# A gated block on one core: the input term of later batches spread by DMA and ScalarE copies, drives in pairs, fourth convolution with the third, and a new order of steps

## The diff under test

- du of batches 2 to 4: delta and du lie side by side in one tile `steps_sb` and are moved together by DMA into `steps_d`, one half of the channels at a time; ScalarE then copies the half of du into `du_ps`. The matmuls with the unit matrix are left for batch 1 alone. `steps_d` holds one batch where `delta_d` held two.
- Drives are computed for two units in one VectorE instruction of 128 x 1024.
- The fourth batch's convolution runs beside the third's in another PSUM bank, and both silus follow under one load of the activation table.
- In the feed-forward matmuls the terms with `xnt_hi` come first, and only the third group of a tile's first step waits for `xnt_lo`.
- The context of batches 3 and 4 is loaded ahead of the feed-forward weights; every place in `PLACED` is new.

```diff
-AHEAD = ((1,), (1,), (1,), (1,), (1, 2), (2,), (), (1,))
...
-    ("bc", 1): dict(S=16.5), ("softplus", 1): dict(A=7.75, V=10.2, G=9.3), ("delta", 1): dict(G=10.85),
-    ("dup_delta", 1): dict(S=21.55), ("gate_in", 2): dict(A=17.4), ("conv", 3, 0): dict(T=28.55), ("gate_in", 3): dict(A=34.1),
-    ("spread", 2, 0): dict(T=29.12), ("spread", 2, 1): dict(T=37.4)
+    ("bc", 1): dict(S=18.85), ("softplus", 1): dict(A=4.25, V=6.35, G=6.15), ("delta", 1): dict(G=6.65),
+    ("dup_steps", 1, 0): dict(S=11.2), ("gate_in", 2): dict(A=14.07), ("conv", 3, 0): dict(T=11.42),
+    ("spread", 2, 0): dict(A=28.65), ("spread", 2, 1): dict(A=35.75)
...
-        elif kind in ("x_dbl", "step") or (kind == "conv" and s[2] == 0):
+        elif kind == "step":
             places = [(s[:2], 2)]
+        elif kind == "x_dbl" or (kind == "conv" and s[2] == 0):
+            places = [(s[:2], 0 if s[1] == B - 1 else 2)]
...
-                elif step[0] == "dup_delta":
-                    sp.wait_ge(delta_ready, C * (b + 1))
-                    if b > 2:
-                        sp.wait_ge(decay_ready, UNITS * (b - 1))
+                elif step[0] == "dup_steps":
+                    c = step[2]
+                    sp.wait_ge(du_ready, C * (b + 1))
+                    if b > 1:
+                        sp.wait_ge(decay_ready, UNITS * (b - 1) + NH * (c + 1))
+                        sp.wait_ge(spread_ready, C * (b - 2) + c + 1)
                     for half in range(2):
                         for r in range(2):
-                            sp.dma_start(delta_d[HALF * half:HALF * half + HALF, b % 2].rearrange("p (c r) t -> p r c t", r=2)[:, r],
-                                         delta[HALF * r:HALF * r + HALF]).then_inc(delta_moved[b], 16)
+                            sp.dma_start(steps_d[HALF * half:HALF * half + HALF, :, 2 * c + r],
+                                         steps_sb[HALF * r:HALF * r + HALF, :, c]).then_inc(steps_moved[b][c], 16)
...
-                    if b >= 3:
-                        act.wait_ge(mixed_ready, C * (b - 2))
...
+                    for z in ((), (1,), (2, 3))[b]:
+                        bank = has(act, ("conv", z))
+                        if z == B - 1:
+                            act.wait_ge(summed, NH + 1)
+                        for c in range(C):
+                            last = act.activation(u[:, z % 3, c], bank[:, c], ACT.Silu, bias=conv_b_sb[:, c:c + 1])
+                        last.then_inc(u_ready, 1)
...
+                elif kind == "spread":
+                    c = step[2]
+                    act.wait_ge(steps_moved[b][c], 64)
+                    act.wait_ge(drive_ready, UNITS * b + NH * c)
+                    act.activation(du_ps[:], steps_d[:, 1, 2 * c:2 * c + 2], ACT.Copy).then_inc(spread_ready, 1)
...
+                several = 1 if n < 2 else 2
                 if n >= N_DRIVE:
-                    dve.wait_ge(scanned, n - N_DRIVE + 1)
-                dve.tensor_tensor(drive[:, n % N_DRIVE], du_ps[:], bc_all[:, b % 2, 0, np][:, None].broadcast_to([P, 2, L]),
-                                  ALU.mult).then_inc(drive_ready, 1)
+                    dve.wait_ge(scanned, n - N_DRIVE + several)
+                dve.tensor_tensor(drive[:, n % N_DRIVE:n % N_DRIVE + several], du_ps[:][:, None].broadcast_to([P, several, 2, L]),
+                                  bc_all[:, b % 2, 0, np:np + several][:, :, None].broadcast_to([P, several, 2, L]),
+                                  ALU.mult).then_inc(drive_ready, several)
...
-                    for ahead in AHEAD[n % NH] if n > 1 else ((), (0, 1))[n]:
-                        if n + ahead < UNITS * B:
-                            drive_of(n + ahead)
+                    if n in (1, 2):
+                        drive_of(n)
+                    elif n % 2 and n + 1 < UNITS * B:
+                        drive_of(n + 1)
...
-                        terms = [(a, x_, k) for k in range(KB) for a, x_ in ((up_hi, xnt_lo), (up_lo, xnt_hi), (up_hi, xnt_hi))]
+                        terms = [(a, x_, k) for a, x_ in ((up_lo, xnt_hi), (up_hi, xnt_hi), (up_hi, xnt_lo)) for k in range(KB)]
                         for t, (a, x_, k) in enumerate(terms):
+                            if i == 0 and w == 0 and m == 0 and t == 2 * KB:
+                                pe.wait_ge(xnt_lo_ready, b + 1)
```

More of the change, by code:

```diff
@@ L55 @@
 PLACED = {
[L56 to L65, removed]
@@ L110 @@
[L110 to L114, removed]
+    ("split_up", 2): dict(A=12.18, G=17), ("split_up", 0): dict(A=7.4, G=9.35), ("split_up", 3): dict(A=13.5, G=19.4),
@@ new lines @@
+    ("split_up", 1): dict(A=8.5, G=9.8), ("step", 1): dict(T=8.22), ("gate_in", 1): dict(A=2.05),
+    ("x_dbl", 1): dict(T=7.7, A=2.75), ("bc", 1): dict(S=18.85), ("softplus", 1): dict(A=4.25, V=6.35, G=6.15),
+    ("delta", 1): dict(G=6.65), ("conv", 2, 0): dict(T=8.43), ("conv", 2, 1): dict(T=9.25), ("conv", 2, 2): dict(T=9.9),
+    ("conv", 2, 3): dict(T=10.22), ("gate_in", 2): dict(A=14.07), ("x_dbl", 2): dict(T=16.82, A=15.15),
+    ("bc", 2): dict(S=36.3), ("step", 2): dict(T=17.62), ("softplus", 2): dict(A=20.85, V=26.9, G=25.35),
@@ new lines @@
+    ("delta", 2): dict(G=25.95), ("conv", 3, 0): dict(T=11.42), ("conv", 3, 1): dict(T=14.5), ("conv", 3, 2): dict(T=15.49),
+    ("conv", 3, 3): dict(T=15.68), ("x_dbl", 3): dict(T=17.95, A=16.05), ("bc", 3): dict(S=66.35), ("step", 3): dict(T=25.1),
+    ("softplus", 3): dict(A=37.5, V=39.45, G=38.45), ("delta", 3): dict(G=39.1), ("finish", 0, 0): dict(V=12.3),
+    ("finish", 0, 1): dict(V=17.6), ("residual", 0): dict(T=17, V=18.6, G=18.45, A=15.35), ("norm", 0): dict(V=19.7, A=18.6),
+    ("normed", 0): dict(T=20.45, A=20.7, V=21.95), ("gate", 0, 1): dict(T=21.17, A=22.85),
@@ new lines @@
+    ("up", 0, 0): dict(T=22.45, V=28.45), ("gate", 0, 2): dict(T=21.25, A=23), ("gate", 0, 0): dict(T=21.1, A=21.45),
+    ("gate", 0, 3): dict(T=21.67, A=25.1), ("silu", 0): dict(A=26.6), ("up", 0, 1): dict(T=22.77, V=28.8),
+    ("up", 0, 3): dict(T=24, V=30.7), ("wins", 0, 0, 0): dict(T=29.85, V=34.9), ("up", 0, 2): dict(T=23.22, V=29.45),
+    ("wins", 0, 1, 1): dict(T=32.9, V=37.9), ("compare", 0, 0): dict(A=28.5, G=29.25),
+    ("wins", 0, 0, 1): dict(T=31.4, V=36.85), ("compare", 0, 1): dict(A=29.05, G=32.4), ("down", 0, 0, 0): dict(T=37),
@@ new lines @@
+    ("down", 0, 0, 1): dict(T=37.32), ("result", 0, None): dict(V=42.1, S=75.35), ("down", 0, 1, 0): dict(T=37.4),
+    ("wins", 0, 1, 0): dict(T=31.67, V=37.65), ("down", 0, 1, 1): dict(T=39.75), ("finish", 1, 0): dict(V=30),
+    ("norm", 1): dict(V=39.8, A=38.3), ("residual", 1): dict(T=30.1, V=35, G=33.15), ("finish", 1, 1): dict(V=34.05),
+    ("normed", 1): dict(T=39.4, A=39.8, V=41.45), ("gate", 1, 0): dict(T=40, A=41.65), ("gate", 1, 1): dict(T=42.35, A=42),
+    ("gate", 1, 2): dict(T=42.47, A=43.15), ("gate", 1, 3): dict(T=42.52, A=44.6), ("silu", 1): dict(A=45.5),
@@ new lines @@
+    ("compare", 1, 0): dict(A=45.9, G=48.25), ("up", 1, 1): dict(T=45, V=48), ("up", 1, 0): dict(T=42.67, V=47.95),
+    ("up", 1, 3): dict(T=49.35, V=49.5), ("wins", 1, 0, 1): dict(T=56.05, V=52.95), ("wins", 1, 0, 0): dict(T=54.55, V=52.3),
+    ("up", 1, 2): dict(T=47.1, V=48.25), ("compare", 1, 1): dict(A=49.2, G=50.25), ("wins", 1, 1, 0): dict(T=57.5, V=53.2),
+    ("down", 1, 0, 0): dict(T=59.72), ("down", 1, 0, 1): dict(T=63.7), ("down", 1, 1, 0): dict(T=74.4),
+    ("down", 1, 1, 1): dict(T=74.77), ("result", 1, None): dict(V=58.2, S=113.05), ("wins", 1, 1, 1): dict(T=57.6, V=53.8),
@@ new lines @@
+    ("finish", 2, 0): dict(V=45.55), ("finish", 2, 1): dict(V=50.7), ("residual", 2): dict(T=54.45, V=51.6, G=53.3),
+    ("norm", 2): dict(V=54.1, A=54.4), ("normed", 2): dict(T=67.65, A=54.9, V=57.45), ("gate", 2, 0): dict(T=75.57, A=57.45),
+    ("gate", 2, 1): dict(T=76.8, A=58.1), ("gate", 2, 2): dict(T=78.45, A=61.65), ("gate", 2, 3): dict(T=79.27, A=68.85),
+    ("up", 2, 0): dict(T=80.35, V=66.6), ("up", 2, 1): dict(T=82.05, V=74.95), ("up", 2, 2): dict(T=83.77, V=75.5),
+    ("silu", 2): dict(A=76.2), ("up", 2, 3): dict(T=84.42, V=76.7), ("compare", 2, 0): dict(A=95.6, V=76.3),
@@ new lines @@
+    ("finish", 3, 0): dict(V=70.16), ("finish", 3, 1): dict(V=95.7), ("wins", 2, 0, 0): dict(T=89.6, V=78.36),
+    ("wins", 2, 0, 1): dict(T=93.32, V=91.1), ("compare", 2, 1): dict(A=107.75, V=82.55),
+    ("residual", 3): dict(T=107.9, V=114.95, G=102.1), ("down", 2, 1, 0): dict(T=115.3), ("norm", 3): dict(A=110.9, V=115.55),
+    ("normed", 3): dict(T=125.12, A=108.3, V=124.15), ("down", 2, 0, 0): dict(T=111.57),
+    ("wins", 2, 1, 0): dict(T=104.6, V=96.3), ("wins", 2, 1, 1): dict(T=105.65, V=99.7),
@@ new lines @@
+    ("up", 3, 1): dict(T=143.6, V=149.05), ("gate", 3, 0): dict(T=128.65, A=143.5), ("gate", 3, 1): dict(T=142.55, A=147.15),
+    ("compare", 3, 0): dict(A=150.9, V=155.35), ("up", 3, 0): dict(T=133.63, V=137.77), ("down", 2, 0, 1): dict(T=114.95),
```

(95 more changed lines are left out.)

46 lines of the change are left out of this document (1 added, 45 removed).

## The computation

```python
# per batch b; conv has 4 taps, A = -exp(A_log)
u     = silu(conv(in_proj_w @ ctx) + conv_b)
dt, Bm, Cm = split(x_proj_w @ u, [8, 16, 16])
delta = softplus(dt_proj_w @ dt + dt_proj_b)
state = state * exp(delta_t * A) + (delta_t * u_t) * B_t      # over t
y     = (state . C_t + D * u) * silu(layernorm(x))
x     = x + tanh(g_xattn) * y
h     = silu(layernorm(x) @ w_gate) * (layernorm(x) @ w_up)
x     = x + tanh(g_ffn) * (keep_2_of_4(h) @ w_down)
```

## Baseline

| what | value |
|---|---|
| median of 3 runs | 208.77 us (208.17 to 208.79) |
| profiled execution | 209.13 us, its span 207.2 us |
| TensorE busy | 178.3 us (86%) |
| VectorE busy | 168.5 us (81%) |
| ScalarE busy | 135.3 us (65%) |
| GpSimd busy | 129.5 us (62%) |
| chain that ended last | TensorE 55%, VectorE 8%, issue 5%, ScalarE 5%, GpSimd 3% |

### One profiled run, no edit

How to read it: one execution, slowest core, us unless ns; L and a number is a source line. 1 busy time by engine, 2 the same in 40 slices (tenths; PEclk the granted TensorE clock), 3 DMA queues, 4 the chain that set the end, 5 groups by cost and what they waited for, 6 DMA issues and landing times.

```text
span 207.2 us, 3455 instructions
## 1 busy us (share of the span) xinstructions
PE 178.3 (86%) x1182; PEld 134.3 (65%) x1182; DVE 168.5 (81%) x267; ACT 135.3 (65%) x260; POOL 129.5 (62%) x118
## 2 busy tenths in 40 slices
PE   7998369276696799979999999877999989999994
PEld 7656136033382598646677976644879866899983
DVE  0779697998999997899999999799799878433761
ACT  2869777984688979979878499584575940044300
POOL 5403997889999779797759977989465800100000
PEclk9999958859999889999999999999999999999999
DMA  5819982964000499000089410000001000010001
GB/s 134 261 42 239 349 340 74 213 128 106 0 0 0 112 217 184 3 0 2 9 209 198 114 41 0 3 0 0 0 6 51 0 3 0 0 51 3 0 0 51
DMA packets 7696, 16.28 MB, mean 79 GB/s; under 512 B 1264, under 2 KB 5632, under 8 KB 6912
## 3 DMA queue, kind: packets, MB, share of 16 engines
q1 hardware_dynamic: 7504, 16.04, 30.2%
q10 hardware_dynamic: 176, 0.04, 0.1%
HBM read 13.32 MB, written 1.18 MB: 70 GB/s over the span
## 4 chain that ended last, share of the span: by engine, by line
PE 55%; DVE 8%; issue 5%; ACT 5%; POOL 3%; DVEq 0%; ACTq 0%; POOLq 0%
PE work L993 22%; PE work L1020 10%; PE y_ps L863 8%; PE decay L1020 3%; PE work L1007 3%; PE work L891 2%; POOL prod L469 2%; DVE state L750 2%; DVE drive L685 2%; ACT decay L512 2%; DVE beats L810 1%; PE du_ps L952 1%; PE du_ps L993 1%; POOL up_lo L434 1%; PE y_ps L857 1%
## 5 line engine op out<-in xcount | busy, mean ns | idle before, releaser
L469 POOL TENSOR_TENSOR prod<-state,bc_all 128x512 f32<-128x512 f32 x64 | 80.7, 1281 | 13.3 <-DVE state L750 9.0
L750 DVE TENSOR_TENSOR_SCAN state<-decay,drive 128x512 f32<-128x512 f32 x64 | 77.1, 1211 | 4.0 <-issue 2.8
L512 ACT ACTIVATE decay<-delta_d,a_neg 128x255 f32<-128x255 f32 x96 | 40.5, 463 | 7.1 <-DVE state L750 4.0
L863 PE MATMUL y_ps<-prod,gather 128*64 128x256 f32 x256 | 36.9, 408 | 9.1 <-POOL prod L469 9.1
L685 DVE TENSOR_TENSOR drive<-du_ps,bc_all 128x512 f32<-128x512 f32 x64 | 42.4, 674 | 1.7 <-PE du_ps L952 1.7
L993 PE MATMUL work<-xnt_lo,up_hi 128*128 128x256 f32 x120 | 35.8, 299 | 0.8 <-DVE xnt_lo L794 0.8
L993 PE MATMUL work<-xnt_hi,up_lo 128*128 128x256 f32 x120 | 34.6, 288 | 0.0
L993 PE MATMUL work<-xnt_hi,up_hi 128*128 128x256 f32 x120 | 34.5, 287 | 0.0
L863 PEld LDWEIGHTS y_ps<-prod,gather 128*64 128x64 f32 x256 | 17.9, 144 | 22.6 <-POOL prod L469 13.0
L993 PEld LDWEIGHTS work<-xnt_lo,up_hi 128*128 128x128 f32 x120 | 23.6, 196 | 5.1 <-issue 3.1
L993 PEld LDWEIGHTS work<-xnt_hi,up_lo 128*128 128x128 f32 x120 | 23.7, 197 | 0.0
(11 more groups left out here) (133 smaller groups left out, 276.7 us busy)
## 6 DMA issues: line engine op xcount, KB each, us to landing
bc_all<-bc_rows_dram SPq DMA_DIRECT2D x12, 512.0 KB, 7.4
bc_all<-bc_rows_dram SPq DMA_DIRECT2D x6, 256.0 KB, 5.8
delta_d<-sp_abs SPq DMA_DIRECT2D x12, 128.0 KB, 2.5
x_sb<-in_x_dram SPq DMA_DIRECT2D x4, 256.0 KB, 6.0
up_raw<-in_w_gate_dram SPq DMA_DIRECT2D x1, 1024.0 KB, 8.9
up_raw<-in_w_up_dram SPq DMA_DIRECT2D x1, 1024.0 KB, 10.0
down_sb<-in_w_down_dram SPq DMA_DIRECT2D x1, 1024.0 KB, 12.0
out_dram<-x_sb SPq DMA_DIRECT2D x3, 256.0 KB, 2.2
```

Of the source, the lines that this page charges most:

```text
L469: pool.tensor_tensor(prod[:, n % N_PROD], state[:, n % N_STATE], bc_all[:, b % 2, 1, step[2] % NH][:, None].broadcast_to([P, 2, L]), ALU.m ...
L512: last = act.activation(decay[n % N_DECAY][:, r, 1:L], steps[:, 1:L], ACT.Exp, scale=a_neg[:, 2 * c + r, np:np + 1])
L750: dve.tensor_tensor_scan(state[:, n % N_STATE].rearrange("p a t -> p (a t)"), decay[n % N_DECAY][:].rearrange("p a t -> p (a t)"), drive[: ...
L863: last = pe.matmul(y_ps[HALF * r:HALF * r + HALF, c], gather[:], prod[:, n % N_PROD, r], start=False, stop=(np == NH - 1), tile_position=( ...
```

## Expected

From about 70 us TensorE's chain bounds the kernel, its relief limited by nearly full VectorE; of VectorE's 3.7 us idle and about 2 us from pairs, 4 us counted: 208.77 to 204.8 us, 8 in 10 between 201.5 and 208.5.

## Measured

The kernel now needs 1.0% less time.

The changed kernel takes 207.3 us (median of 12 runs, 206.2 to 208.42) against 209.65 us for the kernel before on the same chips (12 runs): a ratio of 0.9900, interval 0.9869 to 0.9930. By that ratio it is 2.1 us less, where 4.0 us less (204.8 against 208.77) had been forecast. Some executions of one and the same kernel take 1.5% or more longer than its fastest: the medians here are of all runs, while the ratios, and the differences in us worked out from them, go by the fast runs alone.

A forecast was written before the change was run, and what follows sets the result against it.

The forecast's parts named there:

- 4 us for the parts and the convolution: Whole kernel: VectorE's 3.7 us of idle time and about 2 us from pairs, of both 4 us counted as gain.
- what TensorE is spared pays only as far as VectorE can follow: From about 70 us: TensorE's chain runs almost unbroken, VectorE nearly as full, 27.54 and 28.73 us busy in two 30 us stretches.
- VectorE's idle time of 70 to 130 us, 3.7 us: Two 30 us stretches from 70 us: VectorE, idle for 2.46 and 1.27 us, can give 3.7 us.
- The spreads, the convolution and the low terms, 5.6 us of chain: TensorE's chain: three spreads of about 1 us, fourth convolution 1.94 us and low-part wait 0.70 us come off, 5.6 us.
- the three spreads on the chain: TensorE, du of batches 2 to 4: three of six spreads lie on the chain, about 1 us each.
- The fourth convolution, put at 1.94 us: TensorE's chain: the fourth convolution, 1.94 us, moves into an earlier and emptier stretch.
- The pairs, about 2 us: VectorE's drives: one launch instead of two saves an estimated 0.06 us, about 2 us over 32 pairs.
- The start should stay as it is, give or take half a microsecond: Start of the kernel: with batch 2's softplus earlier, time unchanged, give or take half a microsecond.
- The tail of 30 us, nothing: Last 30 us: the tail keeps its TensorE work and its order, so it gives nothing.
- that it follows the last scan: End of the kernel: the tail of 30 us was placed after the last scan.
- The strongest way to the other side, du arriving late through DMA and ScalarE: Drives at six changes of du: held up about 1 us each, about 210.5 us; slower by over 0.3% given 0.12.
- The high terms first, 0.7 us: Feed-forward matmuls on TensorE's chain: the wait for the low part, 0.70 us, comes off.

## Looking back

### Why the prediction was right in its direction and wrong in its size

**The main cause.** The kernel took 207.3 us, 1.0% less than the kernel before, with an interval of 0.7 to 1.3%. The gain is the balance of two things. The parts of the change (du by DMA and copies, drives in pairs, high terms first) are worth 4.7 us inside the new order: with all three taken back the kernel took 211.31 us, ratio 1.0126 against 0.9900. The new order itself, with the fourth convolution moved, costs 2.6 us: that same kernel was 1.26% slower than the kernel before. The prediction had 4 us for the parts and the convolution, and nothing as the price of the order; the step of it that failed is the start of the kernel, below. The two shares hold for this way of taking the change apart, for parts and order lean on each other, as said below; the three parts together in the old order were not run. In the profiles the span is 2.4 us shorter, by 1.6 us of VectorE's idle time and 0.8 us of its busy time.

**That what TensorE is spared pays only as far as VectorE can follow: borne out. That VectorE's idle time of 70 to 130 us, 3.7 us, would all be won: not so.** TensorE, relieved, stood idle for 7 us of the 30 from 70 us on instead of 2.4, while VectorE was idle for 0.70 us. But of the 3.7 us counted on (2.46 and 1.27 us) VectorE gave 1.8: the 1.27 us from 100 to 130 us stayed as they were. Another 2.1 us came from 130 to 150 us, which the prediction hadn't counted, so that the 3.8 us won between 70 and 150 us come near the 3.7 by luck. And GpSimd, which wasn't in the sum, now has 15% of the chain that ended last, where it had 3%.

**The spreads, the convolution and the low terms, 5.6 us of chain: the worth of a single part was less.** With du spread by TensorE again, and none of the spreads behind sums that hold VectorE up for long, the kernel took 209.06 us, ratio 0.9987: the copies are worth 1.8 us, where the three spreads on the chain had been put at 3.0 us. Beside single drives they seem to be worth nothing: with single drives the kernel was at 1.0115 with the copies and at 1.0126 without them and with the low terms first, no difference. The fourth convolution, put at 1.94 us, wasn't taken back by itself; it is part of the order that cost 2.6 us.

**The pairs, about 2 us: near the time saved on VectorE, too low as their worth here.** VectorE's timeline before and after, with start, duration and instruction:

```profile
57.40 0.68 DVE L685 TENSOR_TENSOR drive<-du_ps,bc_all 128x512 f32<-128x512 f32 x1
58.00 1.21 DVE L750 TENSOR_TENSOR_SCAN state<-decay,drive 128x512 f32<-128x512 f32 x1
59.13 1.26 DVE L685 TENSOR_TENSOR drive<-du_ps,bc_all 128x512 f32<-128x512 f32 x2
60.31 1.21 DVE L750 TENSOR_TENSOR_SCAN state<-decay,drive 128x512 f32<-128x512 f32 x1
```

```profile
65.39 1.19 DVE L699 TENSOR_TENSOR drive<-du_ps,bc_all 128x1024 f32<-128x1024 f32 x1
66.51 1.20 DVE L766 TENSOR_TENSOR_SCAN state<-decay,drive 128x512 f32<-128x512 f32 x1
```

The scan starts 1.18 us after two single drives in a row and 1.12 us after a pair. Over the traces a single drive holds VectorE for 0.58 to 0.60 us and a pair for 1.12 to 1.14 us, which saves 0.04 to 0.06 us a pair and 1.2 to 1.9 us over the 31 pairs. Pairs alone in the old order lowered VectorE's busy time by 1.57 us, which fits. The Trainium skill, Perfetto Trace Analysis, section Optimizing Scalar/DVE Operations, advises larger operations where an engine is saturated, and puts the overhead of one VectorE instruction at about 60 ns on SBUF and 125 ns on PSUM. With the first figure the trace agrees. With the second, which is that for PSUM, where du is read from, it doesn't, and the measurement decides. Yet single drives in the changed kernel made it 4.5 us slower (211.72 us). An order that is laid for pairs, fed with single drives, lost more than the instructions themselves. VectorE was busy 3.3 us longer, and 1.7 us of that were two tiny instructions of one residual, which ran 1.26 and 1.22 us there instead of 0.69 and 0.13 us. Why they did, and where the rest of the 4.5 us went, was not tracked down.

**"The start should stay as it is, give or take half a microsecond": the step that failed.** VectorE's idle time between 45 and 70 us rose from 1.26 to 4.04 us. It now waits 1.28 us for GpSimd's products, which stand behind two splits of the weights (4.66 us) on GpSimd, 1.03 us for the rows of B, and 1.69 us for batch 1's residual. The loss comes with the order and not with the parts: with the three parts taken back VectorE was idle there for 3.79 us, 3.15 us of it in the same three waits. The prediction never named GpSimd, which was busy for 24.77 of these 25 us before. With the rows asked for earlier, one split later and VectorE's part of the softplus one unit later the kernel took 208.0 us, ratio 0.9916, no faster: the wait moved to the last sums of batch 1, which waited for GpSimd, at work without a gap from 43.3 to 66.3 us. So the start gave 2.8 us back, and moving these three places didn't bring it back. Whether more room on GpSimd would wasn't tried.

**The tail of 30 us, nothing: right; that it follows the last scan: not so.** From batch 4's residual matmuls on, before and after differ by 0.1 us. But VectorE's last scan ends 10.7 us ahead of these matmuls before and 11.6 us after, so 0.9 us of the gain was lost in a stretch that the prediction left out.

**The strongest way to the other side, du arriving late through DMA and ScalarE: it didn't happen in the new order, and it did in the old one.** The six copies took 0.59 us each and VectorE didn't wait for one of them. The same copies in the kernel before, with its old order, made it 2.7% slower (214.6 us): VectorE waited 3.16 us for batch 2's first copy, whose DMA came late, and 2.74 us at batch 3. Pairs alone in the old order made it 1.05% slower (211.71 us). Neither part gained anything at the places tried there, and the order gained nothing without them. The new order puts batch 2's softplus early so that du is there in time. That this move is what the start pays for is likely, but no run moved it alone.

**The high terms first, 0.7 us: not settled.** With low terms first the kernel took 208.05 us, 0.6 us more by the ratio, and the intervals overlap.

### What to carry to other kernels

Where a change comes with a new order, the order is a term of the sum with a price of its own, and it is read from every engine that is nearly full in the stretch it rearranges, GpSimd here, not only from the two that stand on the chain. A part with a longer path (DMA and a copy for a matmul) wins only if its input is made early enough: look at when the input is ready in the trace before, and at what has to be moved ahead for it. And a part taken out of an order laid for it can cost more than the part is worth elsewhere: the pairs, taken out of the new order, cost 4.5 us, and put into the old one they gained nothing. Compare both ways, in and out, before a price is put on a part.

### What the runs showed of the hardware

TensorE's clock fell after a wait, and the matmuls behind it took longer. Matmuls of the kernel after, by timeline, with the idle time in brackets, and then the busy time by stretch (the stretch, its length, TensorE's busy time and instructions, and further on, as the third number from the end, the granted clock):

```profile
35.07 3.58 PE L907 MATMUL work<-ctx_t,in_taps 128*128 128x256 f32 x8 [3.12 <-ACT sp_pos L596]
...
39.64 2.86 PE L907 MATMUL work<-ctx_t,in_taps 128*128 128x256 f32 x12
```

```profile
31.00:35.00 4.00, 0.95 (x4) 0.49 (x4) 2.06 (x3) 3.82 (x11) 1.66 (x2) 1.00 0.01 4
35.00:38.60 3.60, 3.53 (x10) 2.36 (x10) 3.60 (x5) 2.46 (x8) 2.84 (x3) 0.54 0.00 0
38.60:42.50 3.90, 3.90 (x23) 2.76 (x24) 3.90 (x5) 3.60 (x8) 3.90 (x4) 0.98 0.37 81
```

The clock is still at 1.00 while TensorE stands for 3.12 us. Then it runs at a granted clock of 0.54, near the lower of its two levels (1.2 GHz of 2.4), and eight matmuls take 3.58 us, 0.45 us each; at 0.98 the same matmuls take 0.24 us each. The Trainium skill, TensorE: Matmul & The Clock Gate, section What's actually happening, describes a gate that halves the clock by how busy the array has been, and the trace agrees. With the copies alone in the old order, where the engines waited more, the clock was 0.84 over 45 to 100 us where it had been 0.95; what that cost by itself was not measured.

GpSimd takes 1.28 us for a product of 128 x 512 where VectorE takes 0.67 us for a drive of the same shape, so one split of the weights, 2.35 us, holds up nearly two products. The Trainium skill, GPSIMD Engine Reference, section Engine selection, puts GpSimd at about half the speed on operations with two inputs, and the trace agrees.
